# Two more cross groups, turned copies on VectorE, and a summing bank shared by two kinds of work

**Profile.** How to read it: one execution, slowest core, us unless ns; L and a number is a source line. 1 busy time by engine, 2 the same in 40 slices (tenths; PEclk the granted TensorE clock), 3 DMA queues, 4 the chain that set the end, 5 groups by cost and what they waited for, 6 DMA issues and landing times.

```text
span 862.5 us, 14816 instructions
## 1 busy us (share of the span) xinstructions
PE 796.5 (92%) x4048; PEld 286.6 (33%) x4048; DVE 575.2 (67%) x499; ACT 602.2 (70%) x4281; POOL 484.1 (56%) x518
## 2 busy tenths in 40 slices
PE   0367999899999999999999999999999999999988
PEld 0123333333333333333333333333333333333333
DVE  0133778688885556888875556788885556888850
ACT  0011688899968568888778568897787557898762
POOL 6777777777777777637257777637347770000000
PEclk9998999999999999999999999999999999999999
DMA  8311311111111111101001111101001110000000
GB/s 312 126 26 28 100 27 28 27 27 28 29 26 27 27 30 27 24 14 28 12 18 28 27 29 27 26 11 27 15 15 28 28 29 6 1 1 2 1 0 1
DMA packets 18498, 27.86 MB, mean 32 GB/s; under 512 B 8865, under 2 KB 9137, under 8 KB 17777
## 3 DMA queue, kind: packets, MB, share of 16 engines
q0 software_dynamic: 16384, 16.81, 8.5%
q1 hardware_dynamic: 1312, 8.53, 2.6%
q10 hardware_dynamic: 720, 1.58, 0.5%
HBM read 26.87 MB, written 0.01 MB: 31 GB/s over the span
## 4 chain that ended last, share of the span: by engine, by line
PE 82%; POOL 7%; ACT 6%; issue 3%; DVE 1%; DMA 1%; DVEq 0%; ACTq 0%
PE proj L557 34%; PE z_ps L571 18%; PE proj L560 13%; POOL rows L354 7%; PE desk_ps L591 6%; ACT prod_x L431 5%; PE proj L547 3%; PE desk_ps L531 3%; PE desk_ps L598 3%; PE proj L591 1%; DVE prod L500 1%; DVE prod_x L513 0%; PE proj L598 0%; ACT vT L410 0%; DMA rows<-tbl,ids_sb 0%
## 5 line engine op out<-in xcount | busy, mean ns | idle before, releaser
L354 POOL DMA_INDIRECT rows<-tbl,ids_sb x512 | 483.4, 944 | 229.0 <-issue 153.9
L500 DVE TENSOR_TENSOR prod<-proj,vT 128x1024 f32<-128x1024 f32 x352 | 416.0, 1217 | 174.3 <-PE proj L557 173.8
L431 ACT ACTIVATE prod_x<-prod_x 128x64 f32<-128x64 f32 x2048 | 489.6, 242 | 46.4 <-DVE prod_x L513 32.8
L431 ACT ACTIVATION_READ_ACCUMULATOR prod_x<-prod_x 128x1 f32 x2048 | 385.9, 188 | 0.0
L557 PE MATMUL proj<-vT,w_sb 64*128 64x512 f32 x1408 | 364.4, 625 | 12.9 <-issue 5.8
L513 DVE TENSOR_TENSOR prod_x<-proj,rows 128x1024 f32<-128x1024 f32 x128 | 156.1, 1219 | 73.1 <-PE proj L560 68.4
L557 PEld LDWEIGHTS proj<-vT,w_sb 64*128 64x128 f32 x1408 | 129.1, 190 | 203.0 <-issue 117.0
L571 PE MATMUL z_ps<-prod,sel 128*32 128x512 f32 x1472 | 176.7, 598 | 0.0
L560 PE MATMUL proj<-w_sb,vT 64*128 64x512 f32 x512 | 138.3, 616 | 0.0
L410 ACT ACTIVATE vT<-desk_ps 128x512 f32<-128x512 f32 x64 | 37.7, 589 | 119.7 <-PE desk_ps L531 119.7
L531 PE MATMUL desk_ps<-ident,rows 128*128 128x128 f32 x256 | 44.0, 297 | 44.7 <-DMA rows<-tbl,ids_sb 42.2
(11 more groups left out here) (28 smaller groups left out, 95.3 us busy)
## 6 DMA issues: line engine op xcount, KB each, us to landing
rows<-tbl,ids_sb POOLq DMA_INDIRECT x512, 2.4
w_sb<-w_cols SPq DMA_DIRECT2D x1, 2944.0 KB, 23.7
w_sb<-w_cols SPq DMA_DIRECT2D x1, 1920.0 KB, 16.0
w_sb<-w_cols SPq DMA_DIRECT2D x1, 1408.0 KB, 11.2
w_sb<-w_cols SPq DMA_DIRECT2D x1, 1024.0 KB, 7.5
w_sb<-w ACTq DMA_DIRECT2D x1, 1024.0 KB
w_sb<-w ACTq DMA_DIRECT2D x1, 512.0 KB
w_sb<-w_cols SPq DMA_DIRECT2D x1, 384.0 KB, 3.1
```

The source lines that it names most:

```text
L354: pool.indirect_dma_start(rows[:, turn % GROUP_RING, blk, at:at + EMBED], None, tables[field], bass.IndirectOffsetOnAxis(ap=ids_sb[:, FIRS ...
L431: last = act.activation(x, x, ACT.Copy, accum_out=z_x[:, blk, at + p:at + p + 1])
L500: dve.tensor_tensor(prod[:, n % PROD_RING, :, 0:width(t)], proj[U % PROJ_RING][:, :, 0:width(t)], target, ALU.mult).then_inc(s_prod, 1)
```

**Starting point.**

- time, median of 3: 864.55 us (864.29 to 865.44)
- profiled execution: time, span: 864.43 us, 862.5 us
- TensorE busy: 796.5 us (92%)
- ScalarE busy: 602.2 us (70%)
- VectorE busy: 575.2 us (67%)
- GpSimd busy: 484.1 us (56%)
- share of the chain that ended last: TensorE, GpSimd, ScalarE: 82%, 7%, 6%
- granted TensorE clock, mean: 0.989

**Task.**

```python
e = jnp.stack([tbl_0[ids[:, 0]], ..., tbl_31[ids[:, 31]]], axis=1)   # (2048, 32, 64)
p = e[:, ids_x, :]
q = e[:, ids_y, :]                                  # the 496 pairs (i < j)
pw = jnp.einsum('bpi,pij->bpj', p, w)
z = jnp.einsum('bpj,bpj->bp', pw, q)
h = jnp.concatenate([z, dense_ctx], axis=1)         # (2048, 512)
h = jnp.maximum(h @ W_top1 + b_top1, 0.0)           # 512
h = jnp.maximum(h @ W_top2 + b_top2, 0.0)           # 256
y = h @ W_top3                                      # 1
```

**Patch.**

- Two more groups go from column units to cross units: 40 cross units a tile instead of 32, 84 column units instead of 92. The cross units cover 160 pairs instead of 128.
- The ring of cross products has four slots instead of two.
- The sums of the first two cross groups lie in otherwise empty columns of a second half of `z_x`, and four products with the identity add them to the third bank of `z_ps`; the other eight are flipped as before.
- For tiles 1 to 3, two twins are turned at a time, into a slot of the `proj` ring instead of `desk_ps`, and VectorE copies them out instead of ScalarE. Tile 0 turns one at a time, into the same ring.
- The second layer's output lies in two banks of `z_sb` instead of a tile of its own, so the copies of the third bank, the flip's copy and the dense rows wait for the whole tower of the tile before.
- The places of the tower's products and of the turns in the list of events are chosen anew, and the halves of the "lone" units are arranged differently.

```diff
-CROSS = {2: [15, 14], 1: [13, 12, 11], 0: [7, 6, 5]}
+CROSS = {2: [15, 14, 13], 1: [13, 12, 11], 0: [7, 6, 5, 4]}
...
+def cross_at(s, g, n):
+    at = 2 * CROSSES.index((s, g)) + n
+    return 32 * at + 20 if at < 2 * SHARED else P + (at - 2 * SHARED) * 2 * GROUP
...
-GROUP_RING, PROJ_RING, PROD_RING, CROSS_RING = 3, 3, 8, 2
+GROUP_RING, PROJ_RING, PROD_RING, CROSS_RING = 3, 3, 8, 4
 SUM_LAG = 3
-LEAD = 6
+LEAD = 5
+TOWER_VISITS = [1, 2, 3, 4, 5, 7, 9, 11]
...
+    ends = [column(n) for n in range(VISIT - 1, TILES * COLUMNS, VISIT)]
+    mids = [column(n) for n in range(VISIT // 2 - 1, TILES * COLUMNS, VISIT)]
+    turns = {}
     for t in range(1, TILES):
-        limit = None
-        for k in range(TWINS - 1, -1, -1):
-            m = TWINS - 1 - k
+        limit = ends[-1]
+        for k in range(TWINS - 2, -1, -2):
             first = min(u for u, x in enumerate(UNITS[t]) if turned_for(x) > k)
-            latest = place(t, first) - LEAD
-            spots = [s for s in mid if place(*s) <= latest and s not in after and (limit is None or s < limit)]
-            spot = spots[-1]
-            assert place(*spot) >= last_use(t - 1, m), (t, k, spot, last_use(t - 1, m), UNIT0[t])
-            after[spot] = ("T", t, k)
+            spot = max(s for s in ends if place(*s) <= place(t, first) - LEAD and s < limit and s not in turns)
+            for m in (TWINS - 1 - k, TWINS - 2 - k):
+                assert place(*spot) >= last_use(t - 1, m), (t, k, spot, last_use(t - 1, m), UNIT0[t])
+            turns[spot] = ("T", t, (k, k + 1))
             limit = spot
-    items = {}
-    for t in range(TILES - 1):
-        spots = [s for s in end if s[0] == t + 1][1:]
-        for n, spot in zip(range(-1, MLP), spots):
-            items[spot] = ("F", t, 0) if n < 0 else ("M", t, n)
-    out = []
-    waiting = []
-    turned = 0
+    towers = {}
+    for t in range(1, TILES):
+        spots = [s for s in mids if s[0] == t and s[1] > 1]
+        for n, v in enumerate(TOWER_VISITS):
+            towers[spots[v]] = ("M", t - 1, n - 1) if n else ("F", t - 1, 0)
...
+def add_quad(out, t, q):
+    out.append(("R", t, q))
+    if q == QUADS - 3:
+        out.append(("G", t, 0))
+    if q % SLOTS == SLOTS - 1 or q == QUADS - 1:
+        out.append(("Z", t, q // SLOTS))
...
                 wait(act, s_flip, t)
-                at = CROSSES.index((s, g)) * PER_CROSS
+                if n == 0:
+                    act.wait_ge(s_zero, 1)
                 for p in range(PER_CROSS):
                     x = prod_x[:, n % CROSS_RING, p * EMBED:(p + 1) * EMBED]
-                    last = act.activation(x, x, ACT.Copy, accum_out=z_x[:, blk, at + p:at + p + 1])
+                    at = cross_at(s, g, p // (2 * GROUP)) + p % (2 * GROUP)
+                    last = act.activation(x, x, ACT.Copy, accum_out=z_x[:, blk, at:at + 1])
                 last.then_inc(s_sum, 1)
...
                 act.wait_ge(s_red, t * QUADS + min(SLOTS * (G + 1), QUADS))
-                wait(act, s_tower, (t - 1) * MLP + H1 // P)
+                wait(act, s_tower, t * MLP if G >= 2 else (t - 1) * MLP + H1 // P)
...
+            def turned(t, ks):
+                dve.wait_ge(s_turn, turn_count(t, ks[0]))
+                slot = proj[RING.index(("T", t, ks)) % PROJ_RING]
+                m = TWINS - 1 - ks[-1]
+                dve.tensor_copy(vT[:, m:m + len(ks), 0:width(t)], slot[:, 0:len(ks), 0:width(t)]).then_inc(s_vt, 1)
...
+            def free_slot(n):
+                if n >= PROJ_RING:
+                    kind, t, x = RING[n - PROJ_RING]
+                    if kind == "T":
+                        pe.wait_ge(s_vt, turn_count(t, x[0]))
+                    else:
+                        pe.wait_ge(s_prod, UNIT0[t] + x + 1)
+                return proj[n % PROJ_RING]
+            def turn(t, ks):
+                into = free_slot(RING.index(("T", t, ks)))
+                for k in ks:
+                    pe.wait_ge(*landed(t, k))
+                    at = (TWINS - 1 - k) % GROUP * P
+                    for blk in range(TILE_BLOCKS[t]):
+                        last = pe.transpose(into[:, ks[-1] - k, blk * P:(blk + 1) * P],
+                                            rows[:, group_turn(t, k) % GROUP_RING, blk, at:at + P], ident[:, :])
                 last.then_inc(s_turn, 1)
...
+            def add_shared(t):
+                pe.wait_ge(s_sum, CROSS0[t] + SHARED * TILE_BLOCKS[t])
+                for blk in range(TILE_BLOCKS[t]):
+                    pe.matmul(z_ps[:, blk * P:(blk + 1) * P], lhsT=z_x[:, blk, 0:P], rhs=ident[:, :],
+                              start=False, stop=False)
             def flip(t):
                 pe.wait_ge(s_sum, CROSS0[t + 1])
                 for blk in range(TILE_BLOCKS[t]):
-                    last = pe.transpose(desk_ps[:, blk * P:(blk + 1) * P], z_x[:, blk, :], ident[:, :])
+                    last = pe.transpose(desk_ps[:, blk * P:(blk + 1) * P], z_x[:, blk, P:2 * P], ident[:, :])
                 last.then_inc(s_flip, 1)
```

More of the change, by code:

```diff
@@ L49 @@
 VISIT = 4
-VISITS = COLUMNS // VISIT
 SLOTS = 16
@@ L53 @@
 CROSS_BANK = ZBANKS - 1
+SHARED = 2
 MLP = H1 // P + H2 // P + 1
@@ L146, in chunk_pairs @@
         return [(2 * a + n, 2 * m), (2 * a + n, 2 * m + 1)]
-    b = 4 * a + 2 * n
-    return [(2 * b + 2, 2 * b + 3), (2 * b, 2 * b + 1)]
+    return [(2 * b, 2 * b + 1) for b in (GROUP * a + 2 * n, GROUP * a + 2 * n + 1)]
 def z_row(c, half):
@@ L153, in z_row @@
     return bank * P + 32 * group + 2 * quad + half
+def cross_at(s, g, n):
+    at = 2 * CROSSES.index((s, g)) + n
+    return 32 * at + 20 if at < 2 * SHARED else P + (at - 2 * SHARED) * 2 * GROUP
 def cross_row(s, g, n, field):
-    return CROSS_BANK * P + CROSSES.index((s, g)) * PER_CROSS + n * 2 * GROUP + field
+    return (CROSS_BANK - 1) * P + cross_at(s, g, n) + field
 def dense_row(d):
     return (CROSS_BANK - 1) * P + 32 * (d // 4) + 28 + d % 4
-GROUP_RING, PROJ_RING, PROD_RING, CROSS_RING = 3, 3, 8, 2
+GROUP_RING, PROJ_RING, PROD_RING, CROSS_RING = 3, 3, 8, 4
@@ L165, with column @@
 SUM_LAG = 3
-LEAD = 6
+LEAD = 5
+TOWER_VISITS = [1, 2, 3, 4, 5, 7, 9, 11]
 def schedule():
-    after = {}
-    mid = [(t, unit_of_column(t, n)) for t in range(TILES) for n in range(1, COLUMNS, VISIT)]
-    end = [(t, unit_of_column(t, n)) for t in range(TILES) for n in range(3, COLUMNS, VISIT)]
     def place(t, u):
         return UNIT0[t] + u
+    def column(n):
+        return n // COLUMNS, unit_of_column(n // COLUMNS, n % COLUMNS)
+    ends = [column(n) for n in range(VISIT - 1, TILES * COLUMNS, VISIT)]
+    mids = [column(n) for n in range(VISIT // 2 - 1, TILES * COLUMNS, VISIT)]
+    turns = {}
@@ L201, in schedule @@
+            turns[spot] = ("T", t, (k, k + 1))
+            limit = spot
+    towers = {}
[3 more added lines that the diff above has]
+            towers[spots[v]] = ("M", t - 1, n - 1) if n else ("F", t - 1, 0)
+    out, cross, quads, turned = [], [], [], 0
     for t in range(TILES):
@@ L203, in schedule @@
             if t == 0:
-                for k in range(turned, turned_for(x)):
-                    out.append(("T", 0, k))
+                out += [("T", 0, (k,)) for k in range(turned, turned_for(x))]
                 turned = max(turned, turned_for(x))
-            lone = {h for h in range(GROUPS) if ("T", t, TWINS - 1 - GROUP * h) in out and ("L", t, h) not in out
-                    and place(t, u) >= lone_before(t, h) + SUM_LAG or x[:2] == ("lone", h)}
-            out += [("L", t, h) for h in sorted(lone) if ("L", t, h) not in out]
+            for h in range(GROUPS):
+                done = {k for e in out if e[:2] == ("T", t) for k in e[2]}
+                ready = TWINS - 1 - GROUP * h in done and place(t, u) >= lone_before(t, h) + SUM_LAG
+                if ("L", t, h) not in out and (ready or x[:2] == ("lone", h)):
+                    out.append(("L", t, h))
@@ L210, in schedule @@
             out.append(("U", t, u))
-            while waiting and place(*waiting[0]) + SUM_LAG <= place(t, u):
-                out.append(("S", *waiting.pop(0)))
+            while cross and place(*cross[0]) + SUM_LAG <= place(t, u):
+                out.append(("S", *cross.pop(0)))
             if x[0] == "cross":
-                waiting.append((t, u))
+                cross.append((t, u))
                 continue
[L216 to L219, removed]
@@ L220, in schedule @@
-            n = nth(t, u) - t * COLUMNS
+            n = nth(t, u)
+            if n % 2:
+                quads.append((t, n % COLUMNS // 2))
+            if (t, u) in towers:
+                out.append(towers[t, u])
             if n % VISIT < VISIT - 1:
                 continue
[L223 to L237, removed]
+            while len(quads) > VISIT // 2:
+                add_quad(out, *quads.pop(0))
+            if (t, u) in turns:
+                out.append(turns[t, u])
+    out += [("S", *w) for w in cross]
@@ L240, with turn_count @@
+    for q in quads:
```

(67 more changed lines are left out.)

**Effect.** The kernel now needs 2.9% more time.

The changed kernel takes 890.58 us (887.6 to 891.88, four runs) against 864.5 us: the ratio is 1.0291, 95% interval 1.0267 to 1.0314. It is slower by 26 us, where 5 us less had been forecast.

The account below looks back on a forecast made before the run. TensorE was taken to set the pace over tiles 1 to 3, with ScalarE full late in tile 0. 864.5 - 10.5 (3.5 in each of three tiles) + 3.5 (end) + 2 (small stalls) = 859.5 us, range 850 to 868.

Parts of the forecast that it names:

- first tower product of each tile: Tiles 1 to 3: it no longer waits 0.85 us for ScalarE's turned copy; with fewer switches, about 1 us saved.
- ScalarE "fits": ScalarE: eight more cross units add 30 us a tile, less 9.4 us of turned copies; fits in 193 us, ring of four.
- The gain in tiles 1 to 3: TensorE: 3.4 us less from fewer columns, 0.9 us given back, about 1 us saved; 3.5 us less in each tile.
- the extra cross units: TensorE, per tile: 42 quads instead of 46 save 3.4 us; the shared bank's four small products give back 0.9 us.
- the rest: Tiles 1 to 3: turning two twins at once saves switches, and the first tower product stops waiting: about 1 us.
- Tile 0 "gains nothing": Tile 0: gathers run to about 175 us, ScalarE is full behind the last, about 20 cross units replace 18; no gain.
- The visits: Visits of six units: VectorE needs 7.0 us and TensorE 6.9 us; small stalls cost some 0.7 us a tile.
- The end: Late last tile: cross units every 3.5 us against ScalarE's 3.8; ScalarE ends 3 to 4 us behind, holding the last flip.
- The strongest way to slower: Saturated ScalarE blocks products through the ring, some 12 us in tile 0, 6 at the end; about 874 us; slower overall: 0.25.

**Why the prediction was wrong.**

The forecast was 859.5 us (850 to 868); the kernel takes 890.6 us.

**The main cause, which the sum did not have.** It said that the first tower product of each tile would no longer wait for ScalarE. It waits 7.84 us instead of 0.85 us. The flip of a tile's cross sums stands two column units later in the next tile than before, and the next tile's cross units come more densely, so three of their sums stand ahead of the flip's copy in ScalarE's list, where there was one. ScalarE may not make any of them before the flip, since they write the buffer that the flip reads, and sits idle for 10.1 to 11.7 us at each boundary (3.8 us before); then the three sums and four copies, 14.3 us, stand ahead of the copy of the flip that the tower needs. TensorE idles 7.84 us, and its next product runs partly at 1.2 GHz, 5.44 to 6.58 us in place of 3.70. Shown twice: with a second half of the buffer, so that the sums need not wait, the kernel took 859.0 us, and with only the flip placed one visit earlier 858.7 us. Of these 32 us, 29.9 are the three waits and the three slower products, more than the whole loss of 26 us. The other 2 lie in tile 0, ahead of any flip: in the profiled executions of these two kernels the lower clock lasted 6.8 us instead of 10.2 between the ninth turn and the last.

**ScalarE "fits".** The sum added 30 - 9.4 us to ScalarE's work for a tile and concluded that it fits in a tile's 193 us with a ring of four. The work was right: 150.0 us busy in one period of a tile before (250 to 446.6 us), 171.9 after (459.6 to 659.8 us). What fails is the step from busy time to fit. The ring lets VectorE run ahead of ScalarE, but does not let ScalarE start before the flip. Moving the flip's copy to the front of ScalarE's order, with the idle time left, returned only 12 us (878.6 us), because the next tower product then waited 3.5 us at all three boundaries.

**The gain in tiles 1 to 3** was put at 3.5 us a tile. Where the wait is lifted, a tile takes 189.6 us instead of 196.6: 7 us, double. From the start of the last tile to the end of the kernel, the final layers and the wait for the last sums included, it is 4.0 us. With the cross groups of before and all the rest of the change, a tile takes 197.8 us, of which 6.9 are the stall; an estimate from these rows is therefore 1.5 us for the extra cross units (forecast 3.4 - 0.9 = 2.5 us) and 5.6 us for the rest, the turns by two, the copies that left ScalarE and the new places (forecast 1 us). How the 5.6 us divide was not measured.

**Tile 0 "gains nothing".** It loses 15.5 us. The sum counted only the cross units behind the last gather (20 in place of 18; by the list they are 21); the loss begins at the ninth twin, at 84 us. From there to the last turn it takes 91.1 us instead of 80.3, with 46 units in it instead of 42. With the cross groups of before (again 42 units) it takes 86.2 us, so about 5 us are the extra units and 6 us the rest of the change; with a lighter ScalarE it stays 91 us. In the trace, TensorE's idle time behind the turns is 12.2 us instead of 7.5, and the lower clock lasts 10.2 us instead of 3.4. The turned copy, now made by VectorE, comes later behind the turn; that its place behind VectorE's products is the reason was not shown, as the copies given back to ScalarE made the kernel slower (894.9 us). Behind the last turn tile 0 takes 84.1 us instead of 79.3, and ScalarE's load is the reason: with cross sums of 2.35 us instead of 3.8 it takes 76.8. That ScalarE is full there was forecast; that four units of buffer would hide it was wrong.

**The visits.** Six units were put at 6.9 to 7.0 us, with small stalls. They take 7.63 us, in the kernel before as well (three in a row between 179 and 202 us), where a visit of five takes 6.50 us. The sixth unit costs 1.13 us, the pace of VectorE's products, and not TensorE's 0.86. A ScalarE with 40% idle time left the 7.63 us as they were. Read from the rows, and not tested with another size of the ring: with three slots TensorE runs ahead at the start of a visit and is held at its end.

**The end** was near: the last flip waits 2.58 us for ScalarE, against 3.5 forecast.

**The strongest way to slower**, about 874 us, named the right engine with the wrong mechanism. It had ScalarE block the products through the ring, 12 us in tile 0 and 6 at the end. Blocking in tile 0 measured 7 us; 30 us came at the boundaries, where the ring is not what blocks.

**Luck.** With the wait lifted the kernel takes 858.7 us, next to the forecast of 859.5. That does not make the rest of the sum right: in that kernel VectorE's first product of tile 1 comes 13.7 us later than before the change, which the sum put at nothing, tiles 1 and 2 take 7.1 us less each instead of 3.5, and the rest 4.0 us less. Misses in both directions cancel.

**What to carry to other kernels.**

When work goes to an engine that is "only" 80% busy, look for the points where that engine waits for another one in its own list, and ask what piles up ahead of them. Here one wait at each of three boundaries, on a shared buffer, turned a gain of 6 us into a loss of 26, and moving one event by one visit returned it. A copy that another engine waits for belongs ahead of work that could not have started without the same event, but putting it there returned only 12 of 32 us here, as the engine had idled before.

Two limits can give the same number (two sums of 3.82 us, a visit of 7.63 us); only a run that moves one of them tells which one holds.

**What was not expected of the hardware.**

A stall of 7.84 us on TensorE costs more than itself: the product behind it took 5.44 to 6.58 us instead of 3.70. After the 3.40 us waits with cross sums of half the steps it took 3.67, 5.24 and 5.29 us, so a wait of that length costs the lower clock at some boundaries and not at others.

A step of ScalarE that sums 128 columns takes 0.294 us and one of 64 columns 0.241 us: 64 more columns add 0.053 us, so the number of steps counts for more than the columns: half the steps brought a cross sum from 3.8 to 2.35 us.
